# Graph layer on eight cores: the merge products of the first two row tiles in the free half of a layer bank

## The edit

`ps_m[0]` and `ps_m[1]` become the two quarters of `ps_z[0]` in columns 256 to 511, where before they were columns 0 to 127 of `ps_z[0]` and of `ps_ax[0]`. Their first products no longer carry `start=True`; the bank was last opened by the layer product of columns 0 to 255. Merge 1 no longer waits until row tile 0 has been read. Both sums wait for both merges, as they read the bank that both write.

```diff
--- before.py
+++ after.py
@@ -89,7 +89,10 @@
         ps_ax = [pb(f"ps_ax{b}") for b in range(2)]
         ps_z = [pb(f"ps_z{half}") for half in range(2)]
         ps_g = [ps_ax[0]] + [pb(f"ps_g{q}") for q in range(1, CT)]
-        ps_m = [ps_z[0], ps_ax[0], pb("ps_m"), ps_ax[1]]
+        ps_third = pb("ps_m")
+
+
+        ps_m = [ps_z[0][:, HW:HW + D], ps_z[0][:, HW + D:], ps_third[:, 0:D], ps_ax[1][:, 0:D]]
 
         raw_landed = [sem(f"raw_landed{s}") for s in range(RAW)]
         small_landed = sem("small_landed")
@@ -281,14 +284,14 @@
             nc.scalar.activation(std[:, 0:HT], mean_sq[:], ACT.Sqrt, bias=var_eps[:]).then_inc(std_done, 1)
 
             act.wait_ge(m_done[3], 1)
-            nc.scalar.activation(squares[:, 3, :], ps_m[3][:, 0:D], ACT.Square, scale=D ** -0.5,
+            nc.scalar.activation(squares[:, 3, :], ps_m[3], ACT.Square, scale=D ** -0.5,
                                  accum_out=end_mean[:, 2:3]).then_inc(square_done[3], 1)
             for t in range(HT, CT):
                 act.wait_ge(square_done[t], 1)
             nc.scalar.activation(std[:, HT:], end_mean[:, 1:3], ACT.Sqrt, bias=var_eps[:]).then_inc(std_done, 1)
 
             act.wait_ge(rstd_done, 2)
-            nc.scalar.activation(y_out[:, 3, :], ps_m[3][:, 0:D], ACT.Copy,
+            nc.scalar.activation(y_out[:, 3, :], ps_m[3], ACT.Copy,
                                  scale=rstd[:, 3:4]).then_inc(end_out_ready[1], 1)
 
 
@@ -375,13 +378,14 @@
             def centred_to_psum(t):
 
                 dve.wait_ge(cen_mean_done, t + 1)
-                nc.vector.tensor_scalar(ps_m[t][:, 0:D], x_res[:, t, :], x_mean[:, 2 + t, 0:1], None,
+                nc.vector.tensor_scalar(ps_m[t], x_res[:, t, :], x_mean[:, 2 + t, 0:1], None,
                                         ALU.subtract).then_inc(end_x_ready[t - HT], 1)
 
             def sum_rows(t):
 
-                dve.wait_ge(m_done[t], 1)
-                nc.vector.tensor_tensor(y[:, t, :], ps_m[t][:, 0:D], x_cen[:, t, :], ALU.add).then_inc(y_ready[t], 1)
+                for i in range(HT):
+                    dve.wait_ge(m_done[i], 1)
+                nc.vector.tensor_tensor(y[:, t, :], ps_m[t], x_cen[:, t, :], ALU.add).then_inc(y_ready[t], 1)
 
             nc.vector.memset(var_eps[:], EPS).then_inc(const_ready, 1)
             for i in range(1, MEANS_AT):
@@ -434,7 +438,7 @@
                                            accum_out=mean_sq[:, 1:2]).then_inc(square_done[1], 1)
 
             dve.wait_ge(m_done[2], 1)
-            nc.vector.bn_stats(end_stats[:], ps_m[2][:, 0:D]).then_inc(end_stats_done, 1)
+            nc.vector.bn_stats(end_stats[:], ps_m[2]).then_inc(end_stats_done, 1)
             dve.wait_ge(end_stats_done, 1)
             nc.vector.bn_aggr(end_mean[:, 0:2], end_stats[:]).then_inc(square_done[2], 1)
 
@@ -447,7 +451,7 @@
             dve.wait_ge(std_done, 2)
             nc.vector.reciprocal(rstd[:, HT:], std[:, HT:]).then_inc(rstd_done, 1)
             dve.wait_ge(rstd_done, 2)
-            nc.vector.tensor_scalar(y_out[:, 2, :], ps_m[2][:, 0:D], rstd[:, 2:3], None,
+            nc.vector.tensor_scalar(y_out[:, 2, :], ps_m[2], rstd[:, 2:3], None,
                                     ALU.mult).then_inc(end_out_ready[0], 1)
 
 
@@ -501,21 +505,18 @@
                 if t >= HT:
 
                     pe.wait_ge(end_x_ready[t - HT], 1)
-                elif t == 1:
-
-                    pe.wait_ge(g_ready[0], LAYERS)
                 rows = slice(t % HT * P, (t % HT + 1) * P)
-                nc.tensor.matmul(ps_m[t][:, 0:D], h[:, t // HT, rows], wm_cen[:, 0, :], start=t < HT, stop=False,
-                                 skip_group_check=t >= HT)
+                nc.tensor.matmul(ps_m[t], h[:, t // HT, rows], wm_cen[:, 0, :], start=False, stop=False,
+                                 skip_group_check=True)
 
             def merge_second(t):
 
                 pe.wait_ge(g_ready[t], LAYERS)
-                nc.tensor.matmul(ps_m[t][:, 0:D], g[:, t, :], wm_cen[:, 1, :], start=False, stop=True,
-                                 skip_group_check=t >= HT).then_inc(m_done[t], 1)
-
-
-            nc.tensor.matmul(ps_m[2][:], warm[:, 0:P], warm, start=True, stop=True)
+                nc.tensor.matmul(ps_m[t], g[:, t, :], wm_cen[:, 1, :], start=False, stop=True,
+                                 skip_group_check=True).then_inc(m_done[t], 1)
+
+
+            nc.tensor.matmul(ps_third[:], warm[:, 0:P], warm, start=True, stop=True)
             for _ in range(WARM - 1):
                 nc.tensor.matmul(ps_z[0][:], warm[:, 0:P], warm, start=True, stop=True)
```

## The computation

```python
def _cxin_conv(x, a, eps, W, b):
    ax = a @ x
    h = ax + (1.0 + eps[0]) * ax
    for i in range(3):
        h = relu(h @ W[i].T + b[i])
    return h
out1 = _cxin_conv(x, adj, eps1, W1, b1)      # x, x2: 4096 x 128; adj: 4096 x 4096, f32
out2 = _cxin_conv(x2, adj, eps2, W2, b2)
merged = concatenate((out1, out2), axis=1)
return layernorm(x + merged @ Wm.T + bm)     # over the 128 columns, eps 1e-5
```

## The kernel as it stood

| what | value |
|---|---|
| time, median of 3 runs | 64.56 us (64.33 to 64.67) |
| time of the profiled execution | 64.82 us |
| its span, slowest of 8 cores | 63.0 us (61.7 to 63.0) |
| TensorE (PE) busy | 56.7 us, 90% |
| VectorE (DVE) busy | 46.7 us, 74% |
| ScalarE (ACT) busy | 35.6 us, 56% |
| GpSimd (POOL) busy | 6.9 us, 11% |
| share of the chain that ended last | PE 56%, DMA 20%, SP queue 10%, DVE 6%, ACT 2% |

### Profiler output for the unedited kernel

The page is one execution under the profiler, slowest core; times in us unless marked ns, Lnnn a source line. Parts: engine busy times, 40 slices in busy tenths (PEclk is TensorE's granted clock), DMA queues, the critical chain, the costliest instruction groups (busy, mean ns, idle before and its releaser), DMA issues.

```text
span 63.0 us, 844 instructions; the slowest of 8 cores (61.7 to 63.0 us)
## 1 busy us (share of the span) xinstructions
PE 56.7 (90%) x255; PEld 43.4 (69%) x255; DVE 46.7 (74%) x117; ACT 35.6 (56%) x81; POOL 6.9 (11%) x17
## 2 busy tenths in 40 slices
PE   5999588899999998999999999999999999999600
PEld 1333354688788576888888888888888888998500
DVE  0000775999993799999997999599599669887750
ACT  5400332436751997499554995697580754961840
POOL 1010552515000080000032000000000000000000
PEclk9999999999999999999999999999999999999999
DMA  0997999999999999999999999997300000000013
GB/s 0 257 261 187 269 296 246 283 328 332 334 349 353 341 314 291 316 320 344 320 328 343 306 372 316 322 300 212 109 34 0 0 0 0 10 0 0 0 61 105
DMA packets 5620, 13.49 MB, mean 214 GB/s; under 512 B 624, under 2 KB 1520, under 8 KB 5616
## 3 DMA queue, kind: packets, MB, share of 16 engines
q1 hardware_dynamic: 5616, 13.44, 68.3%
HBM read 13.18 MB, written 0.26 MB: 213 GB/s over the span
## 4 chain that ended last, share of the span: by engine, by line
PE 56%; DMA 20%; SPq 10%; DVE 6%; ACT 2%; issue 1%
PE ps_ax L459 44%; DMA raw<-in_full 20%; SPq L157 9%; DVE lo L313 4%; PE ps_g L494 3%; PE ps_z L483 1%; PE ps_ax L494 1%; PE ps_z L485 1%; PE ps_z L484 1%; PE ps_ax L508 1%; SPq L146 1%; ACT hi L218 1%; DVE y_out L445 1%; ACT hi L216 1%; ACT y_out L291 1%
## 5 line engine op out<-in xcount | busy, mean ns | idle before, releaser
L218 ACT ACTIVATE hi<-raw 128x512 fp32r<-128x512 f32 (+1 forms) x31 | 18.5, 596 | 9.9 <-DMA raw<-in_full 9.9
L313 DVE TENSOR_TENSOR lo<-raw,hi 128x512 fp32r<-128x512 f32 x31 | 23.1, 745 | 0.5
L459 PE MATMUL ps_ax<-hi 128*128 128x512 f32 x62 | 20.3, 396 | 1.7 <-ACT hi L218 1.5
L459 PE MATMUL ps_ax<-lo,hi 128*128 128x512 f32 x62 | 20.1, 392 | 0.2 <-DVE lo L313 0.2
L459 PE MATMUL ps_ax<-hi,lo 128*128 128x512 f32 x62 | 19.9, 390 | 0.0
L307 DVE TENSOR_TENSOR lo<-raw,hi 128x256 fp32r<-128x256 f32 x31 | 13.0, 420 | 3.4 <-ACT hi L216 3.1
L459 PEld LDWEIGHTS ps_ax<-hi 128*128 128x128 f32 x62 | 11.3, 188 | 5.8 <-DVE hi L303 3.1
L216 ACT ACTIVATE hi<-raw 128x256 fp32r<-128x256 f32 x24 | 10.0, 418 | 8.5 <-DMA raw<-in_full 8.2
L459 PEld LDWEIGHTS ps_ax<-lo,hi 128*128 128x128 f32 x62 | 11.4, 188 | 3.2 <-DVE lo L313 0.8
L459 PEld LDWEIGHTS ps_ax<-hi,lo 128*128 128x128 f32 x62 | 11.6, 188 | 2.5
L303 DVE CAST hi<-raw 128x256 fp32r<-128x256 f32 x7 | 2.3, 330 | 6.9 <-DMA raw<-in_full 6.9
(11 more groups left out here) (66 smaller groups left out, 37.8 us busy)
## 6 DMA issues: line engine op xcount, KB each, us to landing
raw<-in_full SPq DMA_DIRECT2D x31, 384.0 KB, 10.4
par<-in_params SPq DMA_DIRECT2D x2, 192.0 KB, 9.4
raw<-in_first SPq DMA_DIRECT2D x1, 256.0 KB, 6.6
out<-y_out SPq DMA_DIRECT2D x2, 128.0 KB, 1.8
raw<-in_second SPq DMA_DIRECT2D x1, 128.0 KB, 9.7
par<-in_params SPq DMA_DIRECT2D x1, 128.0 KB, 9.2
par<-in_params SPq DMA_DIRECT2D x1, 68.0 KB, 10.6
```

The source lines that it names most:

```text
L218: nc.scalar.activation(hi[:, s, cols], raw[:, r, cols], ACT.Copy).then_inc(hi_ready, 1)
L313: nc.vector.tensor_tensor(lo[:, s, A0:], raw[:, r, A0:], hi[:, s, A0:].bitcast(F32), ALU.subtract).then_inc(lo_ready, 1)
L459: return nc.tensor.matmul(ps_ax[b][:], x_part[:, s, x], adj_part[:, s, A0:], start=False, stop=stop)
```

## Expected

The prediction took the kernel as bound by TensorE behind the input stream, with the change acting only in the tail. One removed wait, worth 0.22 us and nearly all kept, gave 64.38 us, a gain of 0.3%, range 64.05 to 64.7.

## Timing with the edit

Faster: a run takes 0.75% less time than it did.

| | before | after |
|---|---|---|
| time, median (6 runs each) | 64.56 us (64.33 to 64.79) | 64.02 us (63.95 to 64.27) |
| ratio, 95% interval | | 0.9925 (0.9897 to 0.9952) |
| time of the profiled execution | 64.82 us | 63.98 us |
| its span, slowest core | 63.0 us (core 4) | 62.2 us (core 1) |
| PE, DVE, ACT busy | 56.7, 46.7, 35.6 us | 55.5, 47.1, 35.7 us |

The kernel became faster. Executions more than 1.5% above the fastest of their kernel count as slow and are left out of the medians, ratios and means of this document; in the second comparison, under Experiments, these are 1 of 35 of the kernel before, 2 of 12 of the changed kernel (64.72 and 64.91 us) and 1 of 12 of the kernel with the joint wait alone.

A forecast was written before the change was run, and what follows sets the result against it.

The forecast's parts named there:

- merge 1's first product: In the tail on TensorE: in the new bank it runs right behind merge 0's first product, in time now idle.
- The sum of the tail: After the stream: one product of two passes, 0.22 us, is gained; TensorE reaches the last two row tiles some 0.2 us earlier.
- merge 0's second product: On TensorE in the tail: takes over the wait for row tile 0 and moves from 57.38 to about 57.1 to 57.2.
- The price of the joint wait: Sums in the tail: first sum stays about 57.88, relu of row tile 3 at about 58.3; nearly all of 0.2 us kept.
- the likeliest case: Whole kernel time: a change within 0.5% either way, chance 0.65.
- the streamed part: Ahead of the tail: TensorE is bound behind the input stream; the change acts only after the stream is over.
- The adverse case: Tail: TensorE keeps its times, later sums delay VectorE's relu and squares by 0.2 us, about 64.8 us; slower by over 0.5%: 0.11.

## Looking back

### Why the prediction was nearly right, and where its size was off

**The main cause: TensorE no longer waits before the first product of merge 1, which shortens its part of the chain by 0.22 us.** Merge 0 and merge 1 are the merge products of row tiles 0 and 1. The forecast said that merge 1's first product would fill the time in which TensorE waited for ScalarE to read row tile 0. It did. The first products of the two merges, four instructions, take 0.68 us after the change; with only the wait put back in the changed kernel they take 0.93 us, the 0.17 us of idle time before a weight load returns, the stretch from branch 1's last layer to the last store grows from 5.29 to about 5.54 us, and the time is not told apart from that of the kernel before (ratio 0.999, 0.9963 to 1.0017).

**The sum of the tail held.** Forecast was a gain of 0.22 us on TensorE, one product of two passes. On the chain of waits the merge products of tiles 0 and 1 went from 1.23 to 1.01 us. The forecast had merge 0's second product at about 57.1 to 57.2 us instead of 57.38; from merge 0's first product it lies at +0.52 us after the change, which is 57.14 on the time scale of the profile before.

**The price of the joint wait was rightly called small.** Forecast: the first sum starts where it did, and the relu of row tile 3 follows the two sums, at about 58.3 us. Measured, again from merge 0's first product: the sum at +1.26 us in both kernels, the relu at +1.67, which is 58.29. With nothing but the joint wait added to the kernel before, the first sum moved by 0.25 us and the last store by 0.03. So in the stretch from branch 1's last layer to the last store the removed wait is worth about 0.25 us (5.54 to 5.29), the joint wait takes back about 0.03, and about 0.21 remain (5.50 to 5.29). That the forecast's 0.22 us lies so close to this is in part luck: it had the wait a little too short and the joint wait at nearly nothing, and the two misses cancel.

**What missed was the total.** Forecast were 64.38 us, a range of 64.05 to 64.7, and a change within 0.5% as the likeliest case. The first comparison gave 64.02 us, 0.03 us below the range, and a ratio of 0.9925, a change of 0.75%. The step that failed was to take the tail's 0.22 us off the median of three runs and to allow too little for the streamed part ahead of it. The end of that part differs between the cores of one execution by 1.34 us in the profile before and 0.70 us in the one after, and the metric takes the slowest core. A second comparison, 12 executions against 35 of the kernel before, gave 64.18 against 64.42 us, ratio 0.9958 (0.9923 to 0.9992), inside the range and within 0.5%, while the mean span of all cores fell by 0.26 us. So the best estimate of the effect is 0.2 to 0.3 us, 0.3 to 0.5%. The remainder of the first 0.54 us did not come back: neither in the second comparison of the same two kernels, nor with the wait put back in the changed kernel, whose mean span is that of the kernel before (62.15 against 62.14 us). What makes the streamed part vary from run to run, and why the first comparison drew a larger difference, was not examined.

**The adverse case did not come.** It had TensorE keep its times and the later sums cost 0.2 us. TensorE did not keep them, and even in the kernel where the first sum was really 0.25 us later, it cost only 0.03.

**Why the bank was free, and why the sums wait together.** The Trainium skill, "PSUM — Partial Sum Buffer", section "The four PSUM rules", says that a product with the start flag (there `first_mm`) clears the written state of its whole bank, and that a product without it overwrites where that state is clear; by that rule the layer product of columns 0 to 255 also prepares columns 256 to 511. No run here tries it without that layer product. The Trainium skill, same page, section "PSUM bank collisions raise a hardware error", asks to guard PSUM by bank and not by address. No run here shows a collision; what the runs show is the price of keeping to it, 0.03 us where both merges share one bank, and 0.13 us on TensorE where merge 1 sits in a bank whose other half VectorE reads until late.

### What to carry to other kernels

When a product stalls only because its output bank is still being read, look for unused columns in a bank whose last reader is one that the product must wait for anyway; here merge 1 already needed the result of that read, so the move cost no wait, while the twin bank with a later reader kept half of the stall. In a chain of short steps, one gap of 0.2 us on the engine that sets the end was worth just that here, and a consumer made 0.25 us later can be nearly free if its next work is not due yet. For gains below half a per cent on many cores, compare a stretch of the trace on all cores and the mean span of the cores; the slowest core's median can show twice the effect.

### What the runs showed that was not expected

The tail of the changed kernel repeats to 0.02 us on eight cores and in two profiles (5.29 to 5.31 us), while its start is spread over the cores by 0.70 us in one of them and by 1.62 us in the other (54.04 to 55.66). That other execution took 64.91 us, and its excess lies wholly ahead of the tail, on one core. The medians of two comparisons of the very same pair of kernels differed by 0.30 us in what they gave as the gain (0.54 and 0.24 us), as much as the effect itself.
